# Layer 1's products in another order, filler matmuls, an unrolled loop and moved vector work in a four-layer graph kernel

**Trace summary.** How to read it: one execution, slowest core, us unless ns; L and a number is a source line. 1 busy time by engine, 2 the same in 40 slices (tenths; PEclk the granted TensorE clock), 3 DMA queues, 4 the chain that set the end, 5 groups by cost and what they waited for, 6 DMA issues and landing times.

```text
span 1889.9 us, 35459 instructions
## 1 busy us (share of the span) xinstructions
PE 1339.8 (71%) x12995; PEld 1030.5 (55%) x12995; DVE 1376.1 (73%) x4078; ACT 1192.3 (63%) x1609; POOL 997.7 (53%) x961
## 2 busy tenths in 40 slices
PE   0002578797869687796869687796969787877875
PEld 0001465576547566575547566575547565666654
DVE  5622487888779787879769777888769874983476
ACT  2200437885669647875669646975669645983686
POOL 2777747466575547566675457556665557300000
PEclk9999989898889789997889799997989799897988
DMA  4624234213251235114251235114251124000000
GB/s 155 162 51 52 48 88 71 71 36 104 48 108 33 49 86 98 45 32 106 51 105 32 48 87 109 35 30 116 43 104 35 38 47 52 20 13 1 1 1 12
DMA packets 73912, 114.56 MB, mean 61 GB/s; under 512 B 16723, under 2 KB 50646, under 8 KB 73686
## 3 DMA queue, kind: packets, MB, share of 16 engines
q0 software_dynamic: 29696, 60.88, 19.1%
q1 hardware_dynamic: 43990, 50.95, 8.4%
HBM read 103.37 MB, written 8.39 MB: 59 GB/s over the span
## 4 chain that ended last, share of the span: by engine, by line
PE 42%; DVE 23%; ACT 18%; issue 10%; POOL 4%; DMA 0%; SPq 0%; DVEq 0%; POOLq 0%; ACTq 0%; another core or an unknown queue 0%
PE ps_a L996 7%; PE ps_e L848 6%; ACT pos L606 6%; PE ps_m L959 4%; PE ps_e L929 4%; POOL gathered L430 4%; PE ps_m L984 4%; ACT vp_sb L592 3%; PE ps_a L913 3%; DVE best_in L1104 3%; DVE gathered L1207 3%; PE ps_a L948 3%; ACT h L533 3%; PE ps_a L859 2%; ACT pos L666 1%
## 5 line engine op out<-in xcount | busy, mean ns | idle before, releaser
L430 POOL DMA_INDIRECT gathered<-feature_table,idx x832 | 870.5, 1046 | 516.8 <-issue 248.1
L606 ACT ACTIVATE pos<-ps_e,big_dst 128x1024 bf16<-128x1024 f32 x552 | 566.0, 1225 | 30.2 <-PE ps_e L848 17.4
L1320 DVE TENSOR_TENSOR pos<-pos,mask_t 128x1024 bf16<-128x1024 bf16 x512 | 325.1, 688 | 9.8 <-ACT pos L606 9.5
L913 PE MATMUL ps_a<-vp_sb,pos 128*128 128x129 bf16 x3072 | 209.5, 233 | 64.0 <-DVE pos L1341 45.1
L913 PEld LDWEIGHTS ps_a<-vp_sb,pos 128*128 128x128 bf16 x3072 | 193.3, 104 | 81.8 <-DVE pos L1341 60.9
L996 PEld LDWEIGHTS ps_a<-vp_sb,pos 128*128 128x128 bf16 x4096 | 214.7, 104 | 30.4 <-DVE pos L1320 17.3
L996 PE MATMUL ps_a<-vp_sb,pos 128*128 128x102 bf16 x4096 | 229.6, 220 | 0.0
L424 POOL TENSOR_TENSOR all_out<-all_out,recip 128x1024 f32<-128x1024 f32 x8 | 15.4, 1928 | 341.1 <-DVE recip L1418 341.1
L1207 DVE TENSOR_TENSOR gathered<-gathered 128x128 f32<-128x128 f32 (+2 forms) x256 | 128.1, 521 | 56.8 <-DMA gathered<-feature_table,idx 52.4
L1367 DVE CUSTOM_DVE_ANT_0 pos<-ps_e,pos 128x1024 f32<-128x1024 f32 x64 | 78.2, 1222 | 94.3 <-ACT pos L673 89.4
L848 PE MATMUL ps_e<-h_t,src_bc 128*128 128x512 f32 x288 | 140.7, 611 | 0.0
(11 more groups left out here) (175 smaller groups left out, 2339.6 us busy)
## 6 DMA issues: line engine op xcount, KB each, us to landing
adj_sb<-in_adj SPq DMA_DIRECT2D x32, 1024.0 KB, 10.6
gathered<-feature_table,idx POOLq DMA_INDIRECT x832
xin<-in_x SPq DMA_DIRECT2D x8, 512.0 KB, 5.5
x<-in_x SPq DMA_DIRECT2D x8, 512.0 KB, 4.2
feature_table<-h SPq DMA_DIRECT2D x8, 512.0 KB, 6.0
out_x<-xres SPq DMA_DIRECT2D x8, 512.0 KB
over_rows<-feature_table,over_idx POOLq DMA_INDIRECT x96
w_sb<-in_w SPq DMA_DIRECT2D x1, 128.0 KB
```

The source lines that it names most:

```text
L430: pool.indirect_dma_start(out=out, out_offset=None, in_=tables[parity], in_offset=bass.IndirectOffsetOnAxis(ap=index, axis=0)).then_inc(do ...
L606: act.activation(pos[:, head % 2, j, :], wide_e[head % 2 if g else 1], ACT.Relu, bias=big_dst[:, j, head:head + 1], scale=STEEP).then_inc( ...
L913: last = pe.matmul(o, pos[:, part, j, rows(t)], vp[0][:, j, 0, k, part * W:part * W + W], start=(n == 0), stop=(n == 3 * T - 1))
L1320: dve.tensor_tensor(here, here, mask_t[:, j, :], ALU.min).then_inc(pos_ready, 1)
```

**Starting point.**

| what | value |
|---|---|
| median of 3 runs | 1893.32 us (1891.84 to 1895.41) |
| profiled execution | 1892.08 us, span 1889.9 us |
| busy: PE, PEld, DVE, ACT, POOL | 71%, 55%, 73%, 63%, 53% of the span |
| chain that ended last, by engine | PE 42%, DVE 23%, ACT 18%, issue 10%, POOL 4% |
| granted TensorE clock, 893 to 909 us (end of layer 1) | 0.68 |
| granted TensorE clock, 958 to 972 us (end of layer 2) | 0.76 |
| granted TensorE clock, 1002 to 1054 us (heads) | 1.00 |
| first twelve of the projection's instructions (L859) at 966.02 us, and at 1053.29 us | 3.17 us, 1.60 us |

**Task.**

```python
h = relu(layernorm(x)); x = x + L0(adj, h, W, b)   # max over the first 25 neighbours, concat, linear + b, relu
h = relu(layernorm(x)); x = x + L1(h, adj, W, a)   # one-head graph attention:
    # e = leaky_relu(src_i + dst_j, 0.2), masked by adj; softmax(e) @ (h W^T)
h = relu(layernorm(x)); x = x + L2(h, adj, ...)    # dot-product attention: q k^T / sqrt(128), leaky_relu, mask,
    # softmax, @ h, relu
h = relu(layernorm(x)); x = x + L3(h, adj, W, a)   # eight-head graph attention, 16 features a head
return x
```

**Change tried.** Layer 1's products run mask by mask for four destination tiles in four PSUM banks, then tile by tile for the other four. ScalarE copies and scales only the second half of each product, and VectorE adds the first half out of PSUM. The transposition of the next graph's features goes behind layer 1, into two other banks. `keep_warm` issues matmuls whose result is overwritten. One neighbour sum goes from layer 1's sixth tile to layer 2's second step; the moments of the far graph's input go from the end of layer 1 to the fifth head of the graph before. The comparison that builds the one-hot `chosen` has 16-bit operands. The bias of layer 0 is added as three 16-bit rows, one matmul each for four tiles. The hardware loops are written out, on all engines.

```diff
-MISS = 4096.0
+MISS = 1024.0
...
-        place_no = sb("place_no", [P, P])
+        place_no = sb("place_no", [P, P], F16)
...
-        key = sb("key", [P, T])
+        key = sb("key", [P, T], F16)
...
-        turn_banks = [(ps_n[:, :], ps_n[:, :]), (ps_n[:, :], ps_m[:, :]), (ps_a[:, 0, :], ps_a[:, 1, :])]
+        turn_banks = [(ps_n[:, :], ps_n[:, :]), (ps_a[:, 0, :], ps_a[:, 1, :]), (ps_a[:, 0, :], ps_a[:, 1, :])]
+        FIRST_BANKS, NEXT_BANKS = (ps_n[:, :], ps_m[:, :]), (ps_e[:, 2, :], ps_e[:, 3, :])
+        out1_banks = [ps_a[:, 0, :], ps_a[:, 1, :], ps_m[:, :], ps_n[:, :]]
...
 SyncE
-            with sp.Fori(0, B - 3, 2) as even:
-                for parity in range(2):
-                    b = even + parity
-                    load_x_next(b + 2)
-                    load_adj_half(b + 2, 0)
-                    load_residual(b + 1, False)
-                    store_table(b + 2, parity)
-                    load_adj_half(b + 2, 1)
-                    store_out(b)
+            load_x_next(2)
+            for b in range(B - 2):
+                load_adj_half(b + 2, 0)
+                load_residual(b + 1, False)
+                store_table(b + 2, b % 2)
+                if b + 3 < B:
+                    load_x_next(b + 3)
+                load_adj_half(b + 2, 1)
+                store_out(b)
...
 ScalarE
                 if has_next:
-                    next_turn_features(b + 1)
-                    far_row(b + 1, 1 - parity, HALF)
+                    for t in range(HALF, T):
+                        far_row(b + 1, 1 - parity, t)
+                W = C + 1
                 for t in range(T):
                     act.wait_ge(out1_done, b * T + t + 1)
-                    if t >= 2:
-                        act.wait_ge(x2_ready, b * T + t - 1)
-                    act.activation(o1[:, t % 2, :], ps_a[:, t % 2, 0:2 * (C + 1)], ACT.Copy)\
-                        .then_inc(o1_ready, 1)
-                    if has_next and t in (0, 2, 4):
-                        far_row(b + 1, 1 - parity, HALF + 1 + t // 2)
+                    if t >= HALF:
+                        act.wait_ge(x2_ready, b * T + t - HALF + 1)
+                    act.activation(o1[:, t % HALF, :], out1_banks[t % HALF][:, W:2 * W], ACT.Copy,
+                                   scale=beta[:, t, 0:1]).then_inc(o1_ready, 1)
...
                 turn(b, 1, 1)
+                if has_next:
+                    next_turn_features(b + 1, NEXT_BANKS)
...
 TensorE
+                for k in range(3):
+                    pe.matmul(ps_n[:, :], ones_b[:, :], b0_parts[:, k, :].unsqueeze(1).broadcast_to([1, HALF, C]),
+                              start=(k == 0), stop=False)
                 for t in range(HALF):
                     o, tile = ps_n[:, rows(t)], rows(HALF * f + t)
-                    pe.matmul(o, h0_t[:, tile], w0_sb[:, 0, :], start=True, stop=False)
-                    pe.matmul(o, agg_t[:, tile], w0_sb[:, 1, :], start=False, stop=False)
-                    last = pe.matmul(o, ones[0:1, :], b0_sb[:, :], start=False, stop=True)
+                    pe.matmul(o, h0_t[:, tile], w0_sb[:, 0, :], start=False, stop=False)
+                    last = pe.matmul(o, agg_t[:, tile], w0_sb[:, 1, :], start=False, stop=(t == HALF - 1))
...
+            def keep_warm(n, bank):
+                for _ in range(n):
+                    pe.matmul(bank, identh[:, :], before[:, :].unsqueeze(1).broadcast_to([P, 512 // P, P]),
+                              start=True, stop=True)
...
-                if has_next:
-                    next_turn_features(b + 1, False)
-                pe.wait_ge(parts_done, b * GROUP_COUNT + 1)
-                (for t in range(T): both parts, 24 products each, into ps_a[:, t % 2])
-                for f in range(2):
-                    turn(b, 1, f)
+                def product(t, part, j, k, start, stop):
+                    return pe.matmul(out1_banks[t % HALF][:, part * W:part * W + W], pos[:, part, j, rows(t)],
+                                     vp[0][:, j, 0, k, part * W:part * W + W], start=start, stop=stop)
+                pe.wait_ge(v_ready, b * GROUP_COUNT + 1)
+                for bank in out1_banks:
+                    clear(bank)
+                pe.wait_ge(parts_done, b * GROUP_COUNT + 1)
+                for j in range(T):
+                    pe.wait_ge(pos_ready, b * T * (1 + HEADS) + j + 1)
+                    for t in range(HALF):
+                        for part in range(2):
+                            for k in range(3):
+                                last = product(t, part, j, k, False, j == T - 1 and part == 1 and k == 2)
+                        if j == T - 1:
+                            last.then_inc(out1_done, 1)
+                for t in range(HALF, T):
+                    pe.wait_ge(x2_ready, b * T + t - HALF + 1)
+                    for part in range(2):
+                        for n in range(3 * T):
+                            last = product(t, part, n // 3, n % 3, n == 0, n == 3 * T - 1)
+                    last.then_inc(out1_done, 1)
+                keep_warm(20, ps_e[:, 0, :])
+                pe.wait_ge(x2_ready, b * T + HALF + 1)
+                turn(b, 1, 0)
+                if has_next:
+                    next_turn_features(b + 1, NEXT_BANKS)
+                keep_warm(12 if has_next else 20, ps_e[:, 0, :])
+                turn(b, 1, 1)
+                keep_warm(3, ps_e[:, 0, :])
                 pe.wait_ge(h_t_ready, b * 6 + 4)
                 wide(wide_e[0], qk_w[:, 0, :], h_t).then_inc(qk_done, 1)
+                if has_next:
+                    pe.wait_ge(h0_t_ready, (b + 1) * 2 + 2)
                 wide(wide_e[1], qk_w[:, 1, :], h_t).then_inc(qk_done, 1)
...
-                for f in range(2):
-                    turn(b, 2, f)
+                turn(b, 2, 0)
+                keep_warm(18, ps_e[:, 3, :])
+                turn(b, 2, 1)
+                keep_warm(3, ps_e[:, 3, :])
                 project(b, 1)
...
 VectorE
-                o, tot = o1[:, t % 2, :], o1_tot[:, t % 2, :]
-                dve.scalar_tensor_tensor(out=tot, in0=o[:, W:2 * W], scalar=beta[:, t, 0:1], in1=o[:, 0:W],
-                                         op0=ALU.mult, op1=ALU.add).then_inc(v_att, ch.one())
+                tot = o1_tot[:, t % 2, :]
+                dve.tensor_tensor(tot, out1_banks[t % HALF][:, 0:W], o1[:, t % HALF, :], ALU.add).then_inc(v_att, ch.one())
...
-                    if t in (1, 5):
+                    if t == 1:
                         run_sum()
...
-                if has_far:
+                if b == 0:
                     for f in range(2):
-                        next_moments(b + 2, f, nxt)
+                        next_moments(2, f, nxt)
                 run_sum()
...
-                    if t == 4:
+                    if t in (1, 4):
                         run_sum()
...
+                    if head == 4 and b + 3 < B:
+                        for f in range(2):
+                            next_moments(b + 3, f, nxt)
...
+            for k in range(3):
+                dve.tensor_copy(b0_parts[:, k, :], b0_sb[:, :]).then_inc(sv, 1)
+                dve.wait_ge(sv, 13 + 2 * k)
+                if k < 2:
+                    dve.tensor_tensor(b0_sb[:, :], b0_sb[:, :], b0_parts[:, k, :], ALU.subtract).then_inc(sv, 1)
+                    dve.wait_ge(sv, 14 + 2 * k)
...
 TensorE, ScalarE, VectorE (GpSimd likewise with its gathers)
-            with pe.Fori(0, B - 3, 2) as even:
-                for parity in range(2):
-                    attention(even + parity, parity, True, True)
+            for b in range(B - 2):
+                attention(b, b % 2, True, True)
```

More of the change, by code:

```diff
@@ L72, in graph_layers_kernel @@
         b0_sb = sb("b0_sb", [1, C])
+        b0_parts = sb("b0_parts", [1, 3, C], BF16)
+        ones_b = sb("ones_b", [1, P], BF16)
         w1_sb = sb("w1_sb", [P, C])
@@ L152, in graph_layers_kernel @@
         beta = sb("beta", [P, T, HEADS])
-        o1 = sb("o1", [P, 2, 2 * (C + 1)])
+        o1 = sb("o1", [P, HALF, C + 1])
         chosen = o1[:, :, :].rearrange("p a w -> p (a w)").bitcast(F16)[:, 0:N].rearrange("p (t o) -> p t o", t=T)
@@ L402, in _ @@
             pool.memset(eps_sb[:, :], EPS).then_inc(consts, 1)
+            pool.memset(ones_b[:, :], 1.0).then_inc(consts, 1)
             pool.memset(far_sb[:, :], FAR).then_inc(consts, 1)
@@ L410, in _ @@
                       allow_small_or_imprecise_dtypes=True).then_inc(consts, 1)
-            pool.wait_ge(consts, 11)
+            pool.wait_ge(consts, 12)
             pool.affine_select(out=before[:, :], in_=ones_h[:, :], compare_op=ALU.is_gt, fill=0.0,
@@ L507, in _ @@
             gathers(1, 1, False, False)
-            with pool.Fori(0, B - 3, 2) as even:
-                for parity in range(2):
-                    gathers(even + 2 + parity, parity, False, True)
+            for b in range(B - 2):
+                gathers(b + 2, b % 2, False, True)
             finish(B - 2)
```

(34 more changed lines are left out.)

**Outcome.** New time over old: 0.9521, so faster.

The changed kernel took 1802.74 us (median of 4 runs, 1801.85 to 1803.8) against 1892.58 us: a ratio of 0.9521, 95% interval 0.9508 to 0.9535. The span of the profiled execution fell from 1889.9 to 1801.0 us.

The account below looks back on a forecast made before the run. No engine was taken to bound the kernel throughout; waits pass between engines. Some 9 us a graph, about 65 us over eight, plus 7 to 10 us from loops made 75 us, discounted to 66 us: 1827 us, range 1793 to 1860.

Parts of the forecast that it names:

- Layer 1's output: Layer 1's output stretch: VectorE is the limit, and moving one neighbour sum to layer 2's second step gains 2.4 us.
- The prediction's reason for nothing: Layer 1's reordered products: four tiles finish together, but the first no earlier, as TensorE does four times the work per mask.
- Layer 2 giving 1 us back: Layer 2's second step, where VectorE idles a little, takes the moved sum; perhaps 1 us of the gain is lost.
- The further discount of 9 us for later waits: Whole kernel: the summed gain of 75 us is cut to 66 us because later waits take some of it.
- The fillers after layer 1: Before the query/key matmuls at layer 1's end: filler matmuls restore about 3.2 us lost to a granted clock of 0.68.
- The fillers after layer 2: After layer 2: filler matmuls save about 1.5 us of projection and 1 us behind it.
- The bias: Layer 0's float32 bias matmul, about 0.41 us on each of eight tiles, becomes six 16-bit matmuls: 1.5 us gained.
- The loops: Graph boundaries: unrolling drops the back edges, 11.9 us across one against 8.4 us without, some 7 to 10 us in all.
- The way to the slower side: VectorE waits in the heads for an x load, or fillers outlast TensorE's ready inputs: 3 us a graph, about 1915 us.

**Why the forecast of 66 us became 90 us.**

The main causes of the 89.8 us are two. The stretches behind layer 1 (its last residual to layer 2's first scores) and behind layer 2 (its last output matmul to the first head's products) are 35.8 us shorter, and with the filler matmuls alone taken out 36.4 us come back: the fillers hold the clock up (behind layer 1 the granted clock was 1.00 with them and 0.61 without). Layer 1's output is 27.6 us shorter, by the new product order and the moved sum together. The heads give 11.5 us, the graph boundaries 6.3 us.

Taken out of the changed kernel singly, the 16-bit bias rows (the float32 bias back) cost 41 us (1843.81 us), the fillers 34 us (1836.93 us), the moved neighbour sum and moments 18.5 us (1821.28 us) and the new product order 18 us (1820.76 us, with fillers that fit the old order); the loops written out alone took the kernel before from 1890.53 to 1886.83 us. These sum to more than the total for two reasons: in layer 1's output the order and the sum each give back most of what only both together bring (18.7 and 16.3 us against 27.6), and the float32 bias costs the heads of the changed kernel 32.9 us, where the heads of the kernel before were only 11.5 us longer.

That the forecast came as near as it did is in part luck, as its misses had both signs: by its own terms the fillers were to bring some 40 to 46 us (5.7 us a graph) and brought about 36, and layer 1's output some 11 us (1.4 us a graph) where 27.6 came.

- **Layer 1's output: the step that failed.** The prediction called VectorE the limit there, counted one neighbour sum in the stretch where two stood, gave the moved sum all of its 2.4 us and the new order nothing. The size was near, 2.5 to 3.4 us in graphs 0 to 6, but two engines limited that stretch at almost the same length. On the mean of graphs 0 to 6 it takes 21.0 us with the new order and the old sum (VectorE), 20.3 us with the old order and the moved sum (TensorE, a tile every 2.73 us), 21.6 us in the kernel before and 18.7 us with both (the kernel before alone lacks the new split of the combination between ScalarE and VectorE, so its 21.6 us holds what that gave as well). In the last graph, where no search or sum shares VectorE, the stretch fell by 7.3 us, which the forecast left out; with the old order back 7.5 us are lost again. The prediction's reason for nothing was that the first tile comes no earlier, and counted from the first compare it came only 0.1 to 1.2 us earlier. But four tiles are then all but done instead of one: the last product ends 12.6 us behind the start of the first residual (838.42 to 850.98 us), with the old order and fitted fillers 18.8 us behind it. In the kernel before it was 18.1 us, with TensorE busy from the stretch's start without a break, as these lines of it show (the products, the first and the last residual).

```profile
869.40 23.01 PE L913 MATMUL ps_a<-vp_sb,pos 128*128 128x129 bf16 x366 [0.74 <-DVE pos L1341]
...
874.28 0.38 DVE L1357 SCALAR_TENSOR_TENSOR xres<-o_tot,recip,x 128x128 f32<-128x128 f32 x1
...
895.35 0.35 DVE L1357 SCALAR_TENSOR_TENSOR xres<-o_tot,recip,x 128x128 f32<-128x128 f32 x1
```

- **Layer 2 giving 1 us back.** The forecast had layer 2 lose 1 us a graph to the sum moved into it. It lost nothing: 48.3 us with the sum in it, as before. The further discount of 9 us for later waits was not needed.
- **The fillers after layer 1.** Forecast at 3.2 us a graph, measured at 2.2 to 3.5 us in graphs 0 to 6. The mechanism is shown: with the fillers taken out, the granted clock there was 0.61 instead of 1.00 and the query/key matmuls took 5.41 us instead of 3.72. The Trainium skill's page "TensorE: Matmul & The Clock Gate" ("What's actually happening") has the lower clock as the default and activity as what lifts it. The trace agrees: without fillers the clock records show 1.2 GHz from 871.6 to 881.8 us, behind an idle gap of 4.19 us and around one of 4.03 us, and with them 2.4 GHz throughout.
- **The fillers after layer 2.** Forecast at 2.5 us, 1.5 us in the projection and 1 us behind it; 1.7 to 2.8 us came, and without the fillers all of it was lost again (18.5 us over eight graphs against 17.2). The projection's first twelve instructions fell from 3.17 to 1.74 us, as forecast; less came behind it. The first head did not start faster: the granted clock is 0.75 again in the 22 us before it.
- **The bias: mis-sized.** Forecast at 1.5 us a graph. A linear step at full clock fell from about 4.2 to 2.7 us, twice a graph, so 3.0 us of TensorE's time; and in the changed kernel the float32 form also brings up to two clock falls of 1.6 us a graph (48 products in 3.87 instead of 2.27 us), twelve in all. The kernel before had three of those falls. Its heads were 2.6 to 2.7 us longer in the three graphs with one and 1.1 to 2.2 us longer in the other four of graphs 0 to 6; in the last graph, which has no linear step, they were 2.8 us shorter.
- **The loops.** Forecast at 7 to 10 us; the two boundaries with a back edge fell by 6.3 us together, less than the forecast's lower end.
- **The way to the slower side.** The prediction named two. The first, VectorE waiting in the heads for the moved moments' load, did not come: the moments start without a wait, and with the sum and the moments put back the heads changed by 0.8 us over all graphs. The second, fillers that outlast TensorE's wait, is real elsewhere: with the old order and the fillers left where they are, the kernel took 1847.52 us, against 1820.76 us with fitted fillers. In the last graph of the changed kernel it happens too: the stretch behind layer 1 is 13.8 us there, 13.2 us in the kernel before, 12.7 us without fillers and 10.2 us with the old order and fitted ones.

Not forecast at all were 5.0 us between layer 1's first compare and its first residual, and 2.2 us ahead of the first graph's attention. The first is no single part's: each of the five runs that take a part out gives 3.2 to 5.1 us of it back. The second comes back with the float32 bias alone (2.3 us). No run takes out alone that new split of the combination, the 16-bit comparison or the other PSUM banks, so what these give is not shown.

**What to carry to other kernels.**

Before one engine is called the limit of a stretch, work out what the next one would need alone: here 21.0 and 20.3 us, so against 21.6 us either change alone bought at most 0.6 or 1.3 us and both together 2.9 us. A filler matmul pays where TensorE waits and a burst of matmuls lies on the path behind it, and it must end before the awaited input comes; count it against each graph's real idle time, the last one's too. Small one-row matmuls in a stretch bound by TensorE are worth batching even when each looks cheap.

**What the runs showed of the hardware.**

- The granted clock fell behind linear steps with float32 one-row matmuls although the trace shows TensorE busy for all 12.5 us of the window (0.86 over it, 48 products in 3.87 us instead of 2.27 us). In the kernel before, eleven of fourteen such steps were followed by 2.27 us at full clock, so the bias alone does not explain the fall; why it came in some and not in others stays open.
- Single graphs of the same code differ by 1.6 us in layer 2 (48.3 or 49.6 to 50.0 us). In those that are longer the clock records show 3.4 us at 1.2 GHz, in the others none, before and after alike. The last graph's heads differ in the same way: 62.2 us in the kernel before and 65.1 us in the changed one, with 4.9 and 12.2 us at 1.2 GHz; but they took 65.0 us in the kernel before with its loops written out, too, and 62.2 us in the changed one without fillers. What sets this is not shown.
- A back edge of a hardware loop that all engines share cost 2.8 and 3.5 us at the two boundaries, by the kernel with its loops written out. The Trainium skill's "Advanced Engine Details and Errata" ("Control Flow Timing") has a compare-and-branch at about 108 ns. What the boundary pays is 26 to 32 times that, so it is not the branch alone.
